# Letting VectorE wait for the step before last of its own count in both passes of a selective scan

**Trace summary.** How to read it: one execution, slowest core, us unless ns; L and a number is a source line. 1 busy time by engine, 2 the same in 40 slices (tenths; PEclk the granted TensorE clock), 3 DMA queues, 4 the chain that set the end, 5 groups by cost and what they waited for, 6 DMA issues and landing times.

```text
span 8943.3 us, 29681 instructions; the slowest of 8 cores (8921.6 to 8943.3 us)
## 1 busy us (share of the span) xinstructions
PE 1512.2 (17%) x5594; PEld 509.9 (6%) x5664; DVE 3953.3 (44%) x4320; ACT 1602.5 (18%) x1258; POOL 0.2 (0%) x4
## 2 busy tenths in 40 slices
PE   1100010011511000001222222222211323012231
PEld 0000000001100000000000000000000111001110
DVE  2222222222012888886888888888842000330002
ACT  0000000000032555552222222222210000110000
POOL 0000000000000000000000000000000000000000
PEclk9999999999655555555555555555555666556665
DMA  2444444444655000002000000000012222312223
GB/s 46 56 62 60 61 56 62 64 99 127 154 152 136 14 14 14 14 14 46 14 14 14 14 14 14 14 14 14 14 67 58 49 53 47 123 66 53 51 47 113
DMA packets 848504, 474.97 MB, mean 53 GB/s; under 512 B 785536, under 2 KB 797824, under 8 KB 836768
## 3 DMA queue, kind: packets, MB, share of 16 engines
q1 hardware_dynamic: 848320, 473.05, 23.9%
HBM read 330.10 MB, written 142.75 MB: 53 GB/s over the span
## 4 chain that ended last, share of the span: by engine, by line
DVE 40%; DMA 20%; SPq 14%; PE 10%; issue 9%; ACT 5%; DVEq 2%; ACTq 0%
DVE slab L578 13%; SPq L767 10%; PE ps_big L779 5%; DMA fc<-W 4%; DMA fa<-W 4%; DVE slab L584 4%; DVE slab L573 4%; DVE slab L543 4%; DVE slab L548 3%; DMA fa<-x_all 2%; DMA slab<-y_st 2%; PE ps_tr L237 2%; DMA gd_st<-slab 2%; DVE st L210 2%; DMA slab<-xT_st 2%
## 5 line engine op out<-in xcount | busy, mean ns | idle before, releaser
L578 DVE TENSOR_TENSOR_SCAN slab<-slab,carry 128x1024 bf16<-128x1024 bf16 x512 | 1203.6, 2351 | 43.9 <-issue 6.9
L560 ACT ACTIVATE slab<-slab,A_sb 128x1024 bf16<-128x1024 bf16 x512 | 584.6, 1148 | 1862.1 <-DVE slab L584 1322.0
L591 PE MATMUL py<-slab,ident_sb 128*128 128x512 bf16 x1003 | 510.1, 609 | 1620.1 <-DVE slab L584 1620.1
L531 ACT ACTIVATE slab<-fc,bias,A_sb 128x1024 bf16<-128x1024 f32 x512 | 631.7, 1240 | 614.3 <-DVE slab L548 398.1
L791 DVE TENSOR_TENSOR fc<-ps_big,wsrep 128x512 f32<-128x512 f32 x64 | 44.3, 692 | 1467.2 <-PE ps_big L779 1467.2
L779 PE MATMUL ps_big<-slab 128*128 128x512 bf16 x2006 | 477.8, 400 | 1033.4 <-DMA slab<-wq_st 1030.8
L548 DVE SCALAR_TENSOR_TENSOR slab<-slab 128x1024 bf16<-128x1024 bf16 x512 | 627.6, 1226 | 37.8
L573 DVE TENSOR_TENSOR slab<-slab 128x1024 bf16<-128x1024 bf16 x512 | 354.7, 693 | 378.3 <-ACT slab L560 295.4
L237 PE MATMUL ps_tr<-ident_sb,slab 128*128 128x128 bf16 x1024 | 149.4, 299 | 1511.0 <-DVEq L116 1358.0
L543 DVE TENSOR_TENSOR slab<-slab 128x1024 bf16<-128x1024 bf16 x512 | 354.4, 692 | 102.9 <-ACT slab L531 52.8
L584 DVE TENSOR_TENSOR slab<-slab 128x1024 bf16<-128x1024 bf16 x512 | 354.7, 693 | 38.0
(11 more groups left out here) (83 smaller groups left out, 1514.1 us busy)
## 6 DMA issues: line engine op xcount, KB each, us to landing
slab<-wq_st SPq DMA_DIRECT2D x2048, 32.0 KB, 1.8
fa<-x_all SPq DMA_DIRECT2D x24, 2048.0 KB, 12.5
slab<-xT_st SPq DMA_DIRECT2D x96, 512.0 KB, 4.5
fa<-W SPq DMA_DIRECT2D x16, 2048.0 KB, 23.5
wq_st<-slab SPq DMA_DIRECT2D x32, 1024.0 KB, 15.2
fc<-W SPq DMA_DIRECT2D x16, 2048.0 KB, 23.9
xT_st<-slab SPq DMA_DIRECT2D x16, 1024.0 KB, 7.4
dt_st<-slab SPq DMA_DIRECT2D x32, 512.0 KB, 3.2
```

Of the source, the lines that this page charges most:

```text
L531: sfin(s.activation(slab[:, pa : pa + P], fc[:, 0:P], AF.Exp, scale=A_sb[:, dt * N + n : dt * N + n + 1], bias=bias16[:, n : n + 1]))
L560: sfin(s.activation(slab[:, pa : pa + P], slab[:, o_dt_ : o_dt_ + P], AF.Exp, scale=A_sb[:, dt * N + n : dt * N + n + 1]))
L578: nc.vector.tensor_tensor_scan(slab[:, ph_ : ph_ + P], slab[:, pa : pa + P], slab[:, pb_ : pb_ + P], carry[:, dt * N + n : dt * N + n + 1] ...
L591: i = t.matmul(pyt[:, q * QL : (q + 1) * QL], ident[:], slab[:, pg + q * QL : pg + (q + 1) * QL], start=False, stop=(n == N - 1))
```

**Starting point.**

| what | value |
|---|---|
| median time of 3 runs | 8981.51 us (8981.02 to 8989.02) |
| the profiled execution: time, span | 8944.87 us, 8943.3 us |
| spans of the 8 cores | 8921.6 to 8943.3 us |
| VectorE, ScalarE, TensorE matmul busy | 44%, 18%, 17% |
| first pass, L543 and L548 on VectorE | 512 each, mean 692 and 1226 ns |
| second pass, L573, L578 and L584 on VectorE | 512 each, mean 693, 2351 and 693 ns |
| ScalarE's exponentials, L531 and L560 | 512 each, mean 1240 and 1148 ns |
| matmuls of the sum, L591 | mean 609 ns for 128x512, two a step |
| idle before L573, all, and ended by ScalarE | 378.3 us, 295.4 us |
| idle before L543, all, and ended by ScalarE | 102.9 us, 52.8 us |

**Computes.**

```python
# x: (4, 2048, 4096); A: (4096, 16)
dt = softplus(dt_in @ dt_proj_w.T + dt_proj_b)
dA = exp(dt[..., None] * A)
dBx = dt[..., None] * B[:, :, None, :] * x[..., None]
def step(h, inp):
    dA_t, dBx_t, C_t = inp
    h = dA_t * h + dBx_t
    y = einsum('bdn,bn->bd', h, C_t)
    return (h, y)
y = scan(step, h0, ...) + D * x
```

**Patch.** VectorE's wait for its own count at the head of each step asks for one step less than before, in both passes. The other waits, the drains inside a step and all arithmetic stay.

```diff
@@ -537,7 +537,7 @@
                             pb_ = o_dbx + (n % 2) * P
                             ph_ = o_h + (n % 2) * P
                             v.wait_ge(m_s, C["s"])
-                            v.wait_ge(m_v, C["v"])
+                            v.wait_ge(m_v, max(0, C["v"] - 1))
                             if n == 0:
                                 v.wait_ge(m_ld, C["ld"])
                             v.tensor_tensor(slab[:, pb_ : pb_ + P],
```

**Outcome.** The kernel now needs 2.6% less time.

| what | before | changed |
|---|---|---|
| median time, 8 runs each | 8981.27 us (8950.53 to 8997.86) | 8735.29 us (8727.09 to 8779.62) |
| ratio | | 0.9739, 95% interval 0.9717 to 0.9760 |
| span of the profiled execution | 8943.3 us | 8768.0 us |
| first pass, first to last L543, all cores | 1201.1 to 1201.2 us | 1109.4 to 1109.6 us |
| second pass, first L573 to last L612, all cores | 2385.7 to 2391.0 us | 2259.2 to 2289.5 us |

What follows compares the result with a forecast made beforehand. VectorE was taken to set the pace where the change acts. Second pass 120 us, first-pass gap 53 and overlap 13 sum to 186 us off 8981.27, giving 8795 us, range 8762 to 8855.

Steps and rivals of the forecast that it cites:

- a start earlier by gap and overlap: Second-pass steps: L573 starts earlier by 0.17 us idle plus 0.08 us overlap, 0.25 us a step, 120 us over 480.
- the case in which overlapped operations hinder each other: L573 and L543 fall from 0.69 to 1.23 us in both passes, giving about 9305 us; chance of slower 0.02.
- waits already fulfilled are worked off while the engine computes: Second-pass step head: with the count lowered, waits L568 and L572 pass early, so the 0.17 us gap goes.
- the overlap in the first pass: L543 overlapping the short accumulator read could add up to 38 us; a third was taken, 13 us.
- The gap of 0.11 us: First pass, idle between the accumulator read's end and L543's start: 53 us over 480 steps.
- the passes' gain is the gain in time: Both passes: all 186 us saved lie on the path, so the kernel's time falls by all of it.

Runs made afterwards that it cites:

- the first four experiments: Kernel before with count lowered in first pass alone, 8862.91 us; second alone, 8850.01; changed kernel plus drain, 8933.51; kernel before with second-pass own-count wait moved behind TensorE's, 8923.07.

**Why the time fell by more than was predicted.**

The forecast was 8795 us, in a range of 8762 to 8855; the measured median is 8735 us.

**The main cause.** VectorE sets the pace of both passes, and in 960 steps its wait for its own last count made it run empty before the next step could be handed to it. Asking for one count less lets the next operation start 0.09 us before the one ahead has ended. With the first pass changed alone that pass went from 1201 to 1109 us, with the second changed alone it went from 2386 to 2391 us down to 2259 to 2265 us on the six cores whose idle time at the tile boundaries had not grown: 92 + 126 = 218 us. With the wait lowered and a drain put at the head of each step, which makes VectorE run empty again, only 41 of the 218 us stayed.

**That the change would act as a start earlier by gap and overlap: right.** The step of the second pass was forecast to gain 0.25 us and gained 0.26; over 480 steps 120 us were forecast and 126 measured. No operation got longer: the mean of the second pass's first operation (L573) went from 693 to 685 ns and that of the first pass's (L543) from 692 to 687, so the case in which overlapped operations hinder each other did not come.

**That waits already fulfilled are worked off while the engine computes: right.** With the own-count wait moved behind the wait for TensorE, the gap fell from 0.17 to 0.10 us and the pass by 34 us; with the own-count wait taken out altogether, the passes changed by 1.3 and about 5 us against the changed kernel.

**That the overlap in the first pass would be worth a third of 38 us: wrong, and this is the term that was mis-sized.** The last operation of a first-pass step (L548) is followed by an accumulator read of 0.08 us. The prediction allowed the next operation to overlap that read, up to 38 us over 480 steps, but took only a third of it, 13 us, for which it gave no row. The gap of 0.11 us was counted right (50 to 53 us), but the overlap was whole, about 39 us: L543 starts together with the read. The pass gained 92 us, not 66. The trace before already hinted at it: L548 ran from 3001.71 to 3002.94 and its read from 3002.86 to 3002.94, inside the tail of L548, so the read never stood between. With the accumulator output left out, the pass changed by only 4.6 us. With the overlap whole the forecast would have been about 8770 us, which is in the range but still 35 us above the measured median.

**That the passes' gain is the gain in time: right on average, not for the median.** The time fell by 246 us and not by the 186 forecast. Of the 60 us between them 26 are the overlap in the first pass, 6 are the second pass, and 28 lie outside what the passes gained. 218 us off 8981 us give 8763 us, at the lower edge of the range; the median measured was 8735 us. Averaged over the cores of 12 executions before (those measured beside the first four experiments) and 9 after, the span fell from 8945.5 to 8724.5 us, 221 us, close to the passes' gain. The mean of the slowest core fell from 8977.9 to 8743.0 us, 235 us: it stood 32 us above the average core before and 18 us after. The chip's time is that of the slowest core, and a pair of cores falls behind by some tens of microseconds in some executions. With the first pass alone changed it stood 15 us above (4 executions), with the second alone 29 us (4), with the drain added 27 us (9). Whether the smaller spread is the change's doing or chance, no run here settles, and so the cause of the last 28 us stays open; the interval of the ratio (216 to 254 us) holds the 218 us with none of it.

**What a wait between two operations costs.** Here the wait on an operation's own engine cost 0.19 us a step in the first pass and 0.26 us in the second. The Trainium skill, page "VectorE: DVE Perf Modes", section "The DRAIN you can't avoid", says of a chain of eight copies that a semaphore after each costs nothing extra. The section "Rules for kernel authors" of that page of the Trainium skill advises to spare operations and not semaphores. If that held for waits too, the change would have moved nothing, and these runs contradict it; the page does not say that a copy waited for the semaphore of the one before, and what counting one up costs by itself was not tried here. The section on the drain in the Trainium skill also says that a next operation which is not held starts earlier, and that agrees with the trace (0.09 us of overlap). Its picture of a next operation that cannot issue until the pipeline is empty, also in the Trainium skill, fits here only where a wait or a drain asks for that.

**Rivals that fell.** TensorE's clock: in the profiled execution after, core 2 had a granted clock of 1.00 (2.4 GHz) in both passes, where it had 0.50 (1.2 GHz) before; but core 0, with 0.50 in both, shows the same first pass, 1109.4 us, and a second pass that is shorter still, 2263.5 against 2289.5 us. Before the change core 0 had 1.00 in both passes and took 1201.2 and 2390.0 us, core 2 with 0.50 took 1201.1 and 2391.0 us. A gain from the stages that move memory: on the eight cores the part behind the passes lasted 2399 to 2425 us before and 2400 to 2431 us after, so it did not get shorter.

**What to carry to other kernels.**

Look at the engine that sets the pace for waits on its own count: where the data's order is already kept (here by buffers in twos and by the drains inside a step), asking for one step less, or not at all, hands the next operation over in time to overlap the tail of the last, and the price of the wait is the idle gap plus that overlap, times the number of steps. If such a wait must stay, put it last among the waits, so that the fulfilled ones are worked off behind the computing operation; that alone gave 34 us here. When the gain of a stage is a sum of many small steps, judge it by the stage's length on every core, and only then by the time of the slowest core.

**What the hardware showed that was not expected.**

In the profile a matmul of 128x512 in the second pass lasted 609 ns at either granted clock. The windows of core 2 (us of the second pass; PE, PEld, DVE, ACT, POOL busy us with counts; granted clock; DMA share; GB/s), before:

```profile
4149.00:6541.00 2392.00, 541.07 (x1064) 74.17 (x1086) 1951.55 (x1568) 583.41 (x511) 0.00 (x0) 0.50 0.05 14
```

and after the change:

```profile
4047.00:6338.00 2291.00, 541.24 (x1065) 74.26 (x1086) 1907.66 (x1568) 583.51 (x512) 0.00 (x0) 1.00 0.06 14
```

541 us of matmul busy time in both, though the granted clock doubled. The profile models the ends of matmuls, so these figures alone do not show it. But VectorE's copy of the finished sum at the end of each tile (L612) also waited for TensorE just as long in both traces, and so it did on every other core, whichever of the two clocks it had:

```profile
  DVE slab L612: 40.8, 32
```

Whether the matmuls ran no faster, or the recorded clock is not the one that they ran at, was not tried. Since the sum of a step inside a tile ends long before it is asked for, it cost nothing there.

A drain is not the same price everywhere: behind L573, inside a step, the next operation follows 0.07 us after the end. With a drain added at the head of the step, behind an operation that also counts up a semaphore (L584), the next one follows after 0.10 us (from 5000.49 to 5000.59). Whether the counting makes the difference was not tried.

The tile boundaries of the second pass took 284 to 297 us of idle time before L573 on most cores, but 308 to 341 us on one to three pairs of cores in some executions of the kernels with a shorter second pass. On core 2 of the changed kernel a load of the boundary (L492) took longer to land. Time to landing, min, median, max, after and then before:

```profile
DMA to landing us min/median/max: 2.7/3.7/12.5
```

```profile
DMA to landing us min/median/max: 2.5/2.8/8.1
```

On core 0 of the changed kernel, whose boundaries took 294 us, the median was 2.8 us. No core of the kernel before had the longer boundaries in its trace, and none of the changed kernel without the accumulator output had them either (287 to 295 us), so a shorter pass does not bring them about by itself; the cause is open.
